# Routed slots of two 64-row halves in a mixture-of-experts stage

### What does this kernel compute?

```python
scores = sigmoid(xt @ w_router.T)
topk_w, topk_i = top_k(scores, 2)
topk_w = topk_w / sum(topk_w)                # comb holds them at topk_i, zeros elsewhere
gate = silu(einsum('th,eih->tei', xt, wg))   # xt 1024x256, e of 8, i of 640
up = einsum('th,eih->tei', xt, wu)
expert_out = einsum('tei,ehi->teh', gate * up, wd)
out = einsum('te,teh->th', comb, expert_out)
sgate = silu(einsum('th,jih->tji', xt, sg))  # j of 2 shared experts
sup = einsum('th,jih->tji', xt, su)
out = out + einsum('tji,jhi->th', sgate * sup, sd)
x = x + out
```

### What was edited?

Slots of two halves.

A slot still has 128 rows, but its two halves of 64 rows may belong to different experts, so each expert's rows are filled up to multiples of 64, and 20 slots hold any routing. The first half's expert is read from the resident weights. The weights of the second half's expert are loaded for every slot by DMA into one of two buffers, which share space with the first shared expert's weights and with the normalized tokens. For that, all 8 tiles pass through shared expert 0 first, and two through shared expert 1, ahead of the slots; 6 units of shared expert 1 stand behind them. Shared units read the transposed tokens where they lie, without the copy by ScalarE. Pool's scatters wait for units of the shared part in groups of two or three, and its gathers of two tiles at a time wait for units behind the slots. TensorE's program over the slots is written out in place of a loop, and the last token tile's gathered rows are added ahead of its last down product.

```diff
-NU = (T * TOPK + E * (P - 1)) // P
+UR = P // 2
+NU = -(-((T * TOPK + E * (UR - 1)) // UR) // 2)
+GU = KT * 2 * I
-NA = NT // 2
-UA = NA * NSH
+SHARED = [(j, i) for j in range(NSH) for i in range(NT)]
+NF = NT + 2
+NL = len(SHARED) - NF
...
+        x_up = sb("x_up", [P, GU])
+        xn3 = x_up[:, 0:NT * D].rearrange("p (n d) -> p n d", d=D)
+        b_down = sb("b_down", [P, IC * D])
+        b_up = [w_shared[:, 0, 0:GU], x_up[:]]
+        b_dn = [w_shared[:, 0, GU:], b_down[:]]
...
+            def load_up(u, parity):
+                sp.dma_start(b_up[parity], second_expert(u)[:, 0:GU]).then_inc(b_up_in[parity], 16)
+
+            def load_dn(u, parity):
+                sp.dma_start(b_dn[parity], second_expert(u)[:, GU:]).then_inc(b_dn_in[parity], 16)
...
+            def around(u):
+                if u + 3 < NU:
+                    load_slots(u + 3)
+                    sp.wait_ge(gb_ps, NF + u + 2)
+                    load_up(u + 3, 1 - u % 2)
+                if u + 2 < NU:
+                    sp.wait_ge(y_ps, NF + u + 1)
+                    load_dn(u + 2, u % 2)
+                store_slots(u)
...
             for k in range(TOPK):
                 for i in range(NT):
+                    pool.wait_ge(sil_b, 3 + (k * NT + i) * 6 // (TOPK * NT))
                     pool.indirect_dma_start(dram["x_slots"], bass.IndirectOffsetOnAxis(ap=slot_i[:, k, i:i + 1], axis=0),
                                             xn3[:, i, :], None).then_inc(scattered, 16)
...
             for i in range(NT):
-                if i >= NA:
-                    pool.wait_ge(uxT, NU + i + 1)
+                pool.wait_ge(sil_a, NF + NU + 2 + i // 2)
...
+            def pair_up(e, parity, b, c, lo, hi):
+                for k in range(KT):
+                    at = k * 2 * I + c + lo
+                    for w, rows in ((w_routed[:, e, at:at + hi - lo], slice(0, UR)),
+                                    (b_up[parity][:, at:at + hi - lo], slice(UR, P))):
+                        last = pe.matmul(ps[rows, b, 0:hi - lo], xnT[:, k, rows], w, start=k == 0, stop=k == KT - 1)
+                return last
...
+            def pair_down(u, e):
+                n = NF + u
+                pe.wait_ge(b_dn_in[u % 2], 16 * (u // 2 + 1))
+                pe.wait_ge(hT_a, n + 1)
+                pe.wait_ge(hT_b, n + 1)
+                pe.wait_ge(y_done, n)
+                for c in range(IC):
+                    for w, rows in ((w_routed[:, e, GU + c * D:GU + (c + 1) * D], slice(0, UR)),
+                                    (b_dn[u % 2][:, c * D:(c + 1) * D], slice(UR, P))):
+                        last = pe.matmul(ps[rows, 6, 0:D], hidT[:, c, rows], w, start=c == 0, stop=c == IC - 1)
+                last.then_inc(y_ps, 1)
```

More of the change, by code:

```diff
@@ L70 @@
 PACK_A = {"ident": P, "rope_c": 2 * R, "rope_s": 2 * R, "sel": TB * P // 2, "keypos": P}
-PACK_B = {"tril": LQ, "hmask": 4, "w_router": KT * E, "ones": P, "before": P, "rank": E, "upto": E * E, "steps_of": E,
-          "unit_no": NU}
+PACK_B = {"tril": LQ, "hmask": 4, "w_router": KT * E, "ones": P, "before": P, "rank": E, "upto": E * E, "steps_of": STEPS,
+          "unit_no": 2 * NU}
 def before_stage(part, name):
@@ L109, in build @@
         seg = sb("seg", [P, NT])
-        win = sb("win", [P, NT, P], BF16)
         w_shared = sb("w_shared", [P, NSH, WX])
@@ L156, in build @@
         xnT = sb("xnT", [P, KT, P])
-        qcT = sb("qcT", [QC, P])
+        hid = sb("hid", [P, I])
+        kT = hid[:, 0:KT * P].rearrange("p (k t) -> p k t", k=KT)
+        hidT_store = sb("hidT", [P, IC * P])
+        hidT = hidT_store[:].rearrange("p (c t) -> p c t", c=IC)
         ctxT = cut_b(TB, KT, P)
[L159 to L163, removed]
+        win = cut_b(NT * P // 2).bitcast(BF16).rearrange("p (n t) -> p n t", n=NT)
+        qcT = cut_b(P)[0:QC]
+        kr_raw = cut_b(TB, R)
+        kr_t = cut_b(TB, R)
+        cut_h = carve(hidT_store[:])
+        Ktok = cut_h(TB, KVC + R)
+        kv_ext = cut_h(TB, KVC + 1)
+        gtab = cut_h(2, R)
+        KTb = hid[:, KT * P:2 * KT * P].rearrange("p (b t) -> p b t", b=TB)
         Qtok = cut(H, KVC + R)
@@ L223, in build @@
         ends = sb("ends", [P, E])
-        cmp = sb("cmp", [P, NU, E])
-        owner = sb("owner", [P, NU])
-        owner_i = sb("owner_i", [P, NU], I32)
+        cmp = sb("cmp", [P, 2 * NU, E])
+        cmp_s = cmp[:].rearrange("p u e -> p (u e)")[:, 0:E * STEPS].rearrange("p (e s) -> p e s", e=E)
+        owner = sb("owner", [P, 2 * NU])
+        owner_i = sb("owner_i", [P, 2 * NU], I32)
         slot = sb("slot", [P, TOPK, NT])
         slot_i = sb("slot_i", [P, TOPK, NT], U32)
-        xs = sb("xs", [P, D])
+        xs = [sb("xs", [P, D]), xr, xn]
         sil = sb("sil", [P, I])
@@ L237, in build @@
         prT = xn3[:].rearrange("p n d -> p (n d)")[:, 0:NP_ * P].rearrange("p (n t) -> p n t", n=NP_)
-        hid = sb("hid", [P, I])
-        kT = hid[:, 0:KT * P].rearrange("p (k t) -> p k t", k=KT)
-        hidT = sb("hidT", [P, IC, P])
         y_sb = sb("y_sb", [P, D])
-        got = [xn3[:], xT_all[:].rearrange("p n k t -> p n (k t)")]
+        got = [xn3, w_shared[:, 0, 0:NT * D].rearrange("p (n d) -> p n d", d=D)]
         names = """tiles_sent row_in far_ready g_step moe_in zero_set zeroed ws_in wr_in late_in c_xn3 c_xT_ps c_xT lg_ps lg e_done
-            picked_done rank_ps slots_done scattered xs_in uxT_ps uxT ga_ps gb_ps sil_a sil_b hid_a hid_b
+            picked_done rank_ps slots_done scattered uxT_ps uxT ga_ps gb_ps sil_a sil_b hid_a hid_b
             hT_ps hT_a hT_b y_ps y_done y_out out_ready""".split()
         (tiles_sent, row_in, far_ready, g_step, moe_in, zero_set, zeroed, ws_in, wr_in, late_in, c_xn3, c_xT_ps, c_xT, lg_ps, lg, e_done,
-         picked_done, rank_ps, slots_done, scattered, xs_in, uxT_ps, uxT, ga_ps, gb_ps, sil_a, sil_b, hid_a, hid_b,
+         picked_done, rank_ps, slots_done, scattered, uxT_ps, uxT, ga_ps, gb_ps, sil_a, sil_b, hid_a, hid_b,
          hT_ps, hT_a, hT_b, y_ps, y_done, y_out, out_ready) = [sem(n) for n in names]
         gathered = [sem(f"gathered{i}") for i in range(NT)]
+        xs_in = [sem(f"xs_in{q}") for q in range(3)]
+        b_up_in = [sem(f"b_up_in{q}") for q in range(2)]
+        b_dn_in = [sem(f"b_dn_in{q}") for q in range(2)]
         names = """const_in x0_in x_in wk_in wv_in wo_in aw_in ctx_in win_ready dve_step pool_step
@@ L379, in load_slots, with second_expert @@
             def load_slots(u):
-                after(sp, uxT_ps, u)
-                sp.dma_start(xs[:], x_slots[u]).then_inc(xs_in, 16)
+                after(sp, uxT_ps, u - 2)
+                sp.dma_start(xs[u % 3][:], x_slots[u]).then_inc(xs_in[u % 3], 16)
+            def second_expert(u):
+                e = sp.value_load(owner_i[0:1, 2 * u + 1:2 * u + 2], min_val=0, max_val=E - 1)
+                return dram["w_routed"][bass.ds(e, 1)].rearrange("e p n -> p (e n)")
+            def load_up(u, parity):
+                sp.dma_start(b_up[parity], second_expert(u)[:, 0:GU]).then_inc(b_up_in[parity], 16)
+            def load_dn(u, parity):
+                sp.dma_start(b_dn[parity], second_expert(u)[:, GU:]).then_inc(b_dn_in[parity], 16)
             def store_slots(u):
-                sp.wait_ge(y_done, NA + u + 1)
+                sp.wait_ge(y_done, NF + u + 1)
                 sp.dma_start(y_slots[u], y_sb[:]).then_inc(y_out, 16)
+            def around(u):
[7 more added lines that the diff above has]
+                store_slots(u)
             x_slots = dram["x_slots"].rearrange("(u p) d -> u p d", p=P)
             y_slots = dram["y_slots"].rearrange("(u p) d -> u p d", p=P)
+            sp.wait_ge(slots_done, 1)
+            load_dn(1, 1)
             sp.wait_ge(scattered, 16 * TOPK * NT)
[L390 to L396, removed]
+            for u in range(3):
+                load_slots(u)
+            load_up(1, 1)
+            sp.wait_ge(gb_ps, NT)
+            load_up(0, 0)
+            sp.wait_ge(y_ps, NT)
+            load_dn(0, 0)
+            sp.wait_ge(gb_ps, NF + 1)
+            load_up(2, 0)
+            for u in range(NU):
+                around(u)
             for i in range(NT):
@@ L829, in slots @@
                     link(dve.tensor_reduce(slot[:, k, :], rest[:], AX.X, ALU.add))
-                link(dve.tensor_tensor(cmp[:], unit_no[:].unsqueeze(2).to_broadcast([P, NU, E]),
-                                       ends[:].unsqueeze(1).to_broadcast([P, NU, E]), ALU.is_ge))
+                link(dve.tensor_tensor(cmp[:], unit_no[:].unsqueeze(2).to_broadcast([P, 2 * NU, E]),
+                                       ends[:].unsqueeze(1).to_broadcast([P, 2 * NU, E]), ALU.is_ge))
                 link(dve.tensor_reduce(owner[:], cmp[:], AX.X, ALU.add))
@@ L847, in unit_T, with added, shared_out @@
                 dve.tensor_copy(hidT[:, 3:IC, :], ps[:, 5, 0:I - CA].rearrange("p (c t) -> p c t", t=P)).then_inc(hT_b, 1)
-            def shared_out(i, routed):
```

(217 more changed lines are left out.)

15 lines of the change are left out of this document (7 added, 8 removed).

### Where does the old version spend its time?

The page is one execution under the profiler, slowest core; times in us unless marked ns, Lnnn a source line. Parts: engine busy times, 40 slices in busy tenths (PEclk is TensorE's granted clock), DMA queues, the critical chain, the costliest instruction groups (busy, mean ns, idle before and its releaser), DMA issues.

```text
span 577.3 us, 11172 instructions
## 1 busy us (share of the span) xinstructions
PE 545.1 (94%) x4047; PEld 435.7 (75%) x4048; DVE 269.6 (47%) x577; ACT 168.0 (29%) x326; POOL 59.0 (10%) x70
## 2 busy tenths in 40 slices
PE   7979999999999989996899799999999999999897
PEld 6667787788779778884677577777777777777675
DVE  3538776867776268886531122222222222221244
ACT  1234544534443235442321112222222222211111
POOL 2000000000000012222007200000000000006210
PEclk8789999999999999999799799999999999999999
DMA  9600000000792192000702100111111111103111
GB/s 304 239 0 20 19 4 15 18 18 0 261 416 97 24 425 104 1 0 1 275 1 100 55 10 9 36 36 36 36 36 36 36 36 36 37 18 92 45 45 45
DMA packets 19548, 43.71 MB, mean 76 GB/s; under 512 B 2337, under 2 KB 16737, under 8 KB 17986
## 3 DMA queue, kind: packets, MB, share of 16 engines
q1 hardware_dynamic: 16640, 37.77, 17.7%
q0 software_dynamic: 1536, 4.20, 2.3%
q10 hardware_dynamic: 1346, 1.38, 0.8%
HBM read 34.17 MB, written 9.18 MB: 75 GB/s over the span
## 4 chain that ended last, share of the span: by engine, by line
PE 46%; issue 2%; another core or an unknown queue 2%; DVE 1%; ACT 0%; DVEq 0%; ACTq 0%
PE ps L1571 27%; PE ps L1595 14%; PE ps L1179 5%; PE ps L1553 0%; PE ps L1563 0%; DVE hid L841 0%; DVE x_sb L889 0%; DVE hidT L847 0%; DVE xn L767 0%; DVE x_sb L852 0%; ACT hidT L1124 0%; ACT sil L1118 0%; ACT xnT L1129 0%; PE ps L1564 0%
## 5 line engine op out<-in xcount | busy, mean ns | idle before, releaser
L1571 PE MATMUL ps<-w_routed,xnT 128*128 x368 | 106.6, 433 | 0.0
L1571 PEld LDWEIGHTS ps<-w_routed,xnT 128*128 128x128 f32 x368 | 68.1, 190 | 23.0
L1571 PE MATMUL ps<-w_shared,xnT 128*128 128x384 f32 (+1 forms) x256 | 76.6, 444 | 0.0
L1124 ACT COPY hidT<-ps 128x384 f32<-128x384 f32 x39 | 18.7, 480 | 191.0 <-PE ps L1179 169.9
L847 DVE COPY hidT<-ps 128x256 f32<-128x256 f32 x39 | 16.6, 424 | 108.4 <-PE ps L1179 101.2
L1571 PEld LDWEIGHTS ps<-w_shared,xnT 128*128 128x128 f32 x256 | 48.7, 196 | 17.5 <-issue 2.1
L1179 PE MATMUL ps<-consts_a,w_routed 128*128 128x128 f32 x400 | 51.5, 275 | 6.5 <-ACT w_routed L976 2.9
L1179 PEld LDWEIGHTS ps<-consts_a,w_routed 128*128 128x128 f32 x400 | 44.2, 141 | 13.9 <-issue 4.4
L1595 PE MATMUL ps<-w_routed,hidT 128*128 x230 | 53.4, 379 | 0.0
L1595 PEld LDWEIGHTS ps<-w_routed,hidT 128*128 128x128 f32 x230 | 42.1, 190 | 4.8
L1595 PE MATMUL ps<-w_shared,hidT 128*128 128x256 f32 x160 | 39.6, 397 | 6.4 <-DVE hidT L847 5.8
(11 more groups left out here) (165 smaller groups left out, 728.0 us busy)
## 6 DMA issues: line engine op xcount, KB each, us to landing
w_routed<-in_w_routed SPq DMA_DIRECT2D x8, 1920.0 KB, 14.2
w_shared<-in_w_shared SPq DMA_DIRECT2D x1, 3840.0 KB, 12.1
x_slots<-sil SPq DMA_DIRECT2D x16, 184.0 KB, 2.5
xs<-x_slots SPq DMA_DIRECT2D x23, 128.0 KB, 2.0
y_slots<-y_sb SPq DMA_DIRECT2D x23, 128.0 KB, 1.7
w_shared<-in_w_uvo SPq DMA_DIRECT2D x1, 2560.0 KB, 15.4
w_routed<-in_ctxT SPq DMA_DIRECT2D x16, 128.0 KB, 2.3
w_shared<-in_w_uqk SPq DMA_DIRECT2D x1, 1280.0 KB, 6.0
```

The source lines that it names most:

```text
L1124: act.copy(hidT[:, 0:3, :], ps[:, 4, 0:CA].rearrange("p (c t) -> p c t", t=P)).then_inc(hT_a, 1)
L1571: last = pe.matmul(ps[:, b, 0:hi - lo], xnT[:, k, :], w(k * 2 * I + c + lo, hi - lo), start=k == 0, stop=k == KT - 1)
```

### What were the times without the change?

| what | before |
|---|---|
| median of 3 runs | 577.6 us (576.47 to 578.47) |
| the profiled execution: time, span | 579.14 us, 577.3 us |
| TensorE matmul busy | 545.1 us (94%) |
| VectorE, ScalarE, Pool busy | 269.6, 168.0, 59.0 us |
| mean DMA rate over the span | 76 GB/s |
| granted TensorE clock, mean of the span | 0.976 |

### What happened to the run time?

New time over old: 0.9737, so faster.

The changed kernel takes 562.2 us in the median (561.57 to 562.77), the kernel before 577.47 us (576.47 to 578.47): a ratio of 0.9737, interval 0.97 to 0.9775. A second set of runs gave 561.88 us and 0.9732 (0.9686 to 0.9778). The profiled execution of after took 562.37 us with a span of 560.6 us, against 577.3 us before: 16.7 us less. The medians differ by 15.3 us only, because the profiled execution of before, 579.14 us, lay 1.7 us above its median; what follows is cut from the spans.

The account below looks back on a forecast made before the run. TensorE was taken to bound the kernel where the change acts. From 577.6 us, 4 for slots, 7 for pauses and 2 for start and tail were subtracted: 564.6, rounded to 565 us, range 551 to 584.

Parts of the forecast that it names:

- Three slots fewer, each somewhat dearer: Slots: 23 at 7.23 us (166 us) become 20 at about 8.1 us (162 us), 4 us less.
- 0.35 us for the pairs: Slots: fixed cost of paired products in one slot, beside some 0.5 us where groups of pairs begin and end.
- the price of such a product alone, 58 ns: Old kernel's 65-column products: 58 ns alone, at the pace of eight 384-column instructions in 2.74 us; 36 ns each in pairs.
- 10 ns an instruction: Paired products in the slots: what overlap does not hide was read as a fixed cost of about this size.
- The halves run side by side: Gate, up and down products of a slot: two experts' 64-column products overlap on the array's column halves, though not quite twofold.
- the strongest rival: Slots: pairs overlap only 1.6-fold at 256 and 384 columns; 20 slots take 186 us, kernel about 589; slower in all 0.20.
- The pauses return some 7 of 9 us: Shared parts around the slots: 7.2 us lost at the first wait; pauses return some 7 of 9 us in all.
- three scatters that still stand together: Pool's scatters: the reason given why pauses return some 7 and not all 9 us.
- A few microseconds in start and tail: Kernel's start and tail: a few microseconds left there, entered in the sum as 2 us less.
- The weights by DMA stay off the path: Slots: weights loaded by DMA, 1.92 MB a slot, should land within a slot's time and not delay the kernel.

### Why was the prediction right in its sum, and where its steps missed?

The prediction was 565 us, faster; measured were 562.2 us. The main cause of the gain is double. 20 slots at 7.81 us take 9.90 us less than 23 at 7.22 us, because the two column halves of the array run two experts' products at the pace of one. And the pauses keep ScalarE and VectorE from being held up while Pool issues up to sixteen indirect DMAs in a row: that gives back the 7.2 us lost ahead of the slots and the 1.8 us lost behind them. Some 2.2 us go the other way, so that the span is 16.7 us shorter. The slots' part does not show without the pauses: taking both kinds of pauses out of the changed kernel costs 14.75 us (576.63 against 561.88 us) and leaves a ratio of 0.9995, no gain at all.

- **Three slots fewer, each somewhat dearer: counted as 4 us less, measured 9.90.** The mechanism held, the size of one term did not. I took a slot for 8.1 us, with 0.35 us for the pairs (two products, one on each column half), worked out from products of 65 columns at 36 ns each. Two steps of that working were loose: the price of such a product alone, 58 ns, came from a duration that includes the way through the array (from start to start, 0.32 us for 384 columns, it is 54 ns), and 10 ns an instruction would be 0.5 us for the 52 instructions of a slot, not 0.35. And it did not carry over: at 256 and 384 columns a pair costs nothing more than one product, 0.21 and 0.32 us from start to start, as before. What a slot pays over the old 7.23 us lies at the edges of the groups. In one slot of the trace after, the first and second part of gate and up take 2.73 and 1.88 us (2.57 and 1.73 before), the transposes between them 0.70 (0.55), those of the next slot's rows 0.36 (0.22), the down products 2.21 (2.16): together 0.65 us, and 0.59 us in the mean of all slots.
- **The halves run side by side.** Right, and it was the step with the strongest rival: if the pairs had overlapped only 1.6-fold, the kernel would have taken 589 us by the prediction's sum. With all products of the first half of a group ahead of those of the second, in place of alternating, the kernel takes 620.16 us, so the gain hangs on the order too. "TensorE: Matmul & The Clock Gate" of the Trainium skill, Part 3 on packing small matmuls, puts the issue overhead of each further tile at about 4 ns; the trace agrees as far as its two decimals show it, with starts of a pair at 361.83 and 361.84 us. The same part states that matmuls start and end strictly in program order; there the run with the halves in turn differs, since the second half's first instruction starts at 381.04 us and the first half's sixth, which stands ahead of it, at 381.25 us. The measurement decides.
- **The pauses return some 7 of 9 us.** The direction was right, the size too small: they return all 9. With pauses between the scatters alone the old kernel's stretch ahead of the slots went from 56.62 to 49.39 us, the 7.2 us that were lost there, and the wait of 1.77 us behind the slots is gone in the changed kernel. It was wrong to expect a cost from three scatters that still stand together; runs of four cost nothing either. What the prediction did not see is the other side of it: it priced the gathers by the 1.8 us that they cost in the old kernel. In the new one, where sixteen and not twelve of them then follow on one another, they cost 8.7 us: with the pauses between the gathers taken out the kernel takes 570.94 us, and 562.2 us with them. The pauses did not only give back an old loss, they kept a new one away.
- **A few microseconds in start and tail: counted as 2 us less, measured 2.2 us more.** This term had the wrong sign. The stretch ahead of the slots, its two more units set aside, is 6.47 us shorter and not 7.23, mostly because TensorE stands 0.58 us before the first slot. The tail is 0.69 us shorter, but 1.77 us of that is the gathers' wait that went, so the rest of it is 1.08 us longer. The last tile's additions were put ahead of the last down product, which shortens what comes behind it by 0.95 us; but they also stand ahead of the copy that feeds that product, and TensorE waits 2.43 us there, where it waited 0.61 us. That new wait takes back twice what the move gains. The start is 0.36 us longer, which says little: the old kernel with pauses between its scatters, whose start is unchanged, was 0.38 us later at the same place too.
- **The weights by DMA stay off the path.** Nearly: 1920 KB a slot (1.97 million bytes, not quite the 1.92 MB of the prediction) land in time throughout the slots. Only ahead of the first slot TensorE stands: 0.58 us in the first profile, with nothing named that it waited for, and 1.06 us in the second profile of the same kernel, for the first slot's weights.

That the sum came out within 3 us is in part luck: the slots gave 6 us and the pauses 2 us more than counted, start and tail some 4 us less, and the profiled spans differ by 1.4 us more than the medians.

What is left open: what in the chip holds the two engines back during a long run of indirect DMAs. The runs show that it comes with runs of twelve or more and not with runs of four, and that it hits ScalarE as well as VectorE; a release named "remote" says no more. Run lengths between four and twelve weren't tried. The traces of the long runs narrow it a little: without the scatters' pauses ScalarE still starts on time at 314.42 us, when nine scatters had begun, and its next start, at 318.35 us, is 2.6 us late; without the gathers' pauses it starts on time at 528.80 us, when seven gathers had begun, and is 2.6 us late at 532.77 us. Whether the length of the run counts or the number issued in a stretch of time was not tried apart, though a pause of 1.3 to 2.3 us after every fourth scatter was enough.

### What carries over to other kernels?

Look at what an engine off the path issues in a row: sixteen indirect DMAs of Pool back to back stopped the two engines that feed TensorE and cost some 7 to 9 us each time, and waits that split them into groups of up to four cost nothing. When work with fewer than 128 stationary columns must be doubled, put the two halves on the two column halves of the array and alternate them in the program, as in this kernel, where a pair at 256 or 384 columns cost no more than one product; then weigh the edges of the groups, here about 0.6 us a slot. And test the parts of a change by themselves: here the new slots without any pauses gained nothing, the scatters' pauses alone in the old kernel 1.4%, and the whole change, with the gathers' pauses too, 2.7%, because a new layout also moves what may collide.

### What did the runs show of the hardware that was not expected?

- A pair of products on the two column halves costs 0.21 us at 256 and 0.32 us at 384 columns per instruction, no more than a single one over all 128 columns.
- Of the five stretches of a slot, three in column halves and two of full-width transposes, each took 0.05 to 0.16 us longer than in the old kernel, 0.65 us together in one slot.
- TensorE let an instruction for the other half start before three that stood ahead of it in the program (381.04 us against 381.25 us and later).
- A run of sixteen indirect DMAs, one every 1.25 to 1.27 us, held up the copies that ScalarE and VectorE make for TensorE until 2.8 us (scatters, changed kernel without their pauses) and 3.1 us (gathers without theirs) after the last one ended.
- After TensorE had waited 4.27 or 6.85 us, part of the next microseconds ran at the lower of its two levels (granted clock 0.60 and 0.72, and 0.67 and 0.65, in windows of 5 us), and the down product took 4.6 us and not 2.32.
